# The order of the third tile's sums, the projection and the turn of k in a decayed linear attention

## The diff under test

On TensorE, `add_state(c, 2, 0)` and `inter(c, 2)` move ahead of `cumulate`, and `add_state(c, 2, 1)` and `intra(c, 2)` move ahead of `project` and `turn_k`. On VectorE the statistics of the group ahead move in front of q and those of the second norm behind the decays, and `ms` moves behind the division of the sums. On GpSimd the first norm's block moves ahead of the second norm's. No instruction is added or taken away.

```diff
@@ block.tensor, in a step @@
                 if new:
                     make_k(n)
+                if cur:
+                    add_state(c, 2, 0)
+                    inter(c, 2)
+                if new:
                     cumulate(n)
...
                 if cur:
-                    add_state(c, 2, 0)
-                    inter(c, 2)
+                    add_state(c, 2, 1)
+                    intra(c, 2)
                 if old:
                     project(m)
                 if new:
                     turn_k(n)
-                if cur:
-                    add_state(c, 2, 1)
-                    intra(c, 2)
                 if new:
                     scores(n, 0)
@@ block.vector, in a step @@
                 if cur:
                     copy_state(c, 0)
-                if 0 <= e < N_GROUPS:
-                    dve.wait_ge(s_h2, e + 1)
-                    statistics(stat2[e % GROUPS], mv2[e % GROUPS], ve2[e % GROUPS], s_st2, e, h2[e % GROUPS], LN_EPS)
+                if ahead and cur:
+                    dve.wait_ge(s_hload[a % H_RING], loaded(a))
+                    statistics(stat[ar], mv[ar], ve[ar], s_stat, a, h[a % H_RING], LN_EPS)
                 if new:
                     dve.wait_ge(s_qe, n + 1)
                     dve.scalar_tensor_tensor(q[r][:, :], eq[r][:, :], 1.0, xqk_ps, ALU.min, ALU.max).then_inc(s_q, 1)
...
                     dve.reciprocal(er[r][:, :, :], eu[r][:, :, :]).then_inc(s_lam, 1)
-                if ahead:
+                if ahead and not cur:
                     dve.wait_ge(s_hload[a % H_RING], loaded(a))
                     statistics(stat[ar], mv[ar], ve[ar], s_stat, a, h[a % H_RING], LN_EPS)
+                if 0 <= e < N_GROUPS:
+                    dve.wait_ge(s_h2, e + 1)
+                    statistics(stat2[e % GROUPS], mv2[e % GROUPS], ve2[e % GROUPS], s_st2, e, h2[e % GROUPS], LN_EPS)
...
-                if old:
-                    dve.wait_ge(s_osq, m + 1)
-                    dve.tensor_scalar(ms[mr][:, :], ss[mr][:, :], 1.0 / D, RMS_EPS, ALU.mult, ALU.add).then_inc(s_ms, 1)
                 if cur:
                     copy_state(c, 2)
                     dve.wait_ge(s_nd, TILES * (c + 1))
                     dve.reciprocal(rden[c % GROUPS][:, :, :], nd_he[:, :, :, E]).then_inc(s_on, 1)
...
+                if old:
+                    dve.wait_ge(s_osq, m + 1)
+                    dve.tensor_scalar(ms[mr][:, :], ss[mr][:, :], 1.0 / D, RMS_EPS, ALU.mult, ALU.add).then_inc(s_ms, 1)
@@ block.gpsimd, in a step: the block `if ahead:` (rn, xn) moves in front of the block `if done:` (rn2, sc2, y) @@
```

More of the change, by code:

```diff
@@ L783, in _ @@
                 er_, mr, ar = e % GROUPS, m % GROUPS, a % GROUPS
+                if ahead:
+                    pool.wait_ge(s_stat, 3 * a + 3)
+                    pool.tensor_tensor(rn[ar][:, 0, :], ve[ar][:, 0, :], minus_half[:, :], ALU.pow).then_inc(s_ln, 1)
+                    pool.wait_ge(s_ln, 3 * a + 1)
+                    pool.tensor_tensor(rn[ar][:, 1, :], ve[ar][:, 1, :], rn[ar][:, 0, :], ALU.mult).then_inc(s_ln, 1)
+                    pool.wait_ge(s_ln, 3 * a + 2)
+                    for j in range(TILES):
+                        ins = pool.tensor_scalar(xn[ar][:, j, :], h[a % H_RING][:, j, :], rn[ar][:, 0, j:j + 1],
+                                                 rn[ar][:, 1, j:j + 1], ALU.mult, ALU.add)
+                    ins.then_inc(s_ln, 1)
                 if done:
@@ L796, in _ @@
                     ins.then_inc(s_y, 1)
[L797 to L806, removed]
                 if old:
```

## What the kernel has to compute

```python
h = concatenate([tok(x), txt], axis=1)                 # (16, 576, 128)
xn = layernorm(h)
q, k, v = split(xn @ qkv_w.T + qkv_b)                  # 8 heads of 16
q = (elu(q) + 1) / 4;  k = elu(k) + 1
log_l = log(0.9 + 0.1 * sigmoid(xn @ decay_w.T + decay_b))
c = clip(cumsum(log_l), -50, 50)
kd, qd = k * exp(-c), q * exp(c)
out = (qd . cumsum(kd v)) / (qd . cumsum(kd) + 1e-6)
out = out @ out_w.T + out_b
h = h + out * rsqrt(mean(out * out) + 1e-8) * norm_scale
result = h + layernorm(h)                              # the last block, as the kernel computes it
```

## Where the time went without the edit

| | before |
|---|---|
| median of 3 runs | 298.14 us (296.5 to 298.57) |
| the profiled execution, its own time | 298.77 us |
| its span | 297.0 us |
| mean granted TensorE clock | 0.968 of full speed |
| TensorE matmul busy | 263.5 us, 89% |
| TensorE weight load busy | 207.6 us, 70% |
| VectorE busy | 186.2 us, 63% |
| GpSimd busy | 168.6 us, 57% |
| ScalarE busy | 145.1 us, 49% |
| chain that ended last, by engine | PE 53%, DVE 24%, ACT 11%, POOL 6% |

### Profiler output for the unedited kernel

The page is one execution under the profiler, slowest core; times in us unless marked ns, Lnnn a source line. Parts: engine busy times, 40 slices in busy tenths (PEclk is TensorE's granted clock), DMA queues, the critical chain, the costliest instruction groups (busy, mean ns, idle before and its releaser), DMA issues.

```text
span 297.0 us, 13635 instructions
## 1 busy us (share of the span) xinstructions
PE 263.5 (89%) x5750; PEld 207.6 (70%) x5750; DVE 186.2 (63%) x839; ACT 145.1 (49%) x419; POOL 168.6 (57%) x326
## 2 busy tenths in 40 slices
PE   0788899999999999999999999999999999999630
PEld 0443678877877887877788787778877787787520
DVE  2263374767766766776767678676767767766331
ACT  3115335555556555555646555554565555555210
POOL 6030331577557657755765766577567657753563
PEclk9999799999999999999999999999999999999955
DMA  5700010121121122122212221221231122101111
GB/s 184 193 0 7 23 55 22 39 83 50 44 75 55 52 62 83 40 62 69 67 47 55 83 58 41 68 70 37 63 84 55 51 64 82 43 24 49 30 29 26
DMA packets 26305, 17.26 MB, mean 58 GB/s; under 512 B 3458, under 2 KB 25602, under 8 KB 26244
## 3 DMA queue, kind: packets, MB, share of 16 engines
q1 hardware_dynamic: 26244, 16.38, 19.4%
HBM read 6.47 MB, written 4.72 MB: 38 GB/s over the span
## 4 chain that ended last, share of the span: by engine, by line
PE 53%; DVE 24%; ACT 11%; POOL 6%; issue 3%; DMA 1%; POOLq 0%; SPq 0%; ACTq 0%; DVEq 0%
ACT sq L594 7%; PE bankS L336 6%; PE bankN L390 5%; PE bankT L427 5%; PE bankST L411 5%; PE bankX L462 5%; PE bankX L466 4%; PE bankT L438 4%; PE bankN L374 4%; PE bankV L454 4%; DVE stat L653 4%; DVE on L755 3%; POOL h L811 3%; DVE tt L762 3%; POOL rr L809 3%
## 5 line engine op out<-in xcount | busy, mean ns | idle before, releaser
L559 ACT ACTIVATE A<-bankS 128x512 f32<-128x512 f32 x72 | 43.0, 598 | 52.2 <-PE bankS L341 52.2
L390 PEld LDWEIGHTS bankN<-vp,A 64*64 64x64 f32 x2304 | 50.0, 134 | 3.0 <-issue 1.2
L390 PE MATMUL bankN<-vp,A 64*64 64x17 f32 x2304 | 52.0, 205 | 0.0
L336 PE MATMUL bankS<-qbd,k 64*64 64x256 f32 x576 | 51.9, 396 | 0.0
L411 PE MATMUL bankST<-vp,ktok 64*64 64x68 f32 x512 | 42.9, 234 | 0.0
L799 POOL TENSOR_TENSOR rn<-ve,minus_half 128x3 f32<-128x3 f32 x24 | 21.0, 876 | 37.3 <-DVE ve L661 37.3
L786 POOL TENSOR_TENSOR rn<-ve,minus_half 128x3 f32<-128x3 f32 x24 | 20.7, 862 | 34.0 <-DVE ve L661 34.0
L811 POOL TENSOR_TENSOR h<-h,tt 128x384 f32<-128x384 f32 x24 | 24.1, 1005 | 23.5 <-DVE tt L762 23.5
L653 DVE BATCH_NORM_STATS2 stat<-h 128x6 f32<-128x128 f32 x144 | 31.2, 272 | 6.3 <-POOL h L811 6.3
L411 PEld LDWEIGHTS bankST<-vp,ktok 64*64 64x64 f32 x512 | 30.6, 133 | 6.0 <-issue 2.7
L804 POOL TENSOR_SCALAR xn<-h,rn 128x128 f32<-128x128 f32 x72 | 31.8, 455 | 2.5
(11 more groups left out here) (120 smaller groups left out, 533.4 us busy)
## 6 DMA issues: line engine op xcount, KB each, us to landing
qbd<-q SPq DMA_DIRECT2D x96, 48.0 KB, 1.9
result<-y SPq DMA_DIRECT2D x48, 96.0 KB, 2.4
h<-in_txt SPq DMA_DIRECT2D x32, 96.0 KB, 2.6
h<-in_txt SPq DMA_DIRECT2D x16, 64.0 KB, 2.6
pix<-in_patches SPq DMA_DIRECT2D x1, 512.0 KB, 6.1
h<-himg SPq DMA_DIRECT2D x7, 64.0 KB, 1.9
pix<-in_patches SPq DMA_DIRECT2D x1, 384.0 KB, 4.8
wts<-in_weights SPq DMA_DIRECT2D x1, 324.0 KB, 4.5
```

What stands on the lines that cost most here:

```text
L336: pe.matmul(sc_ps[C * half:C * half + C, hh, :], k[r][ch, x0:x0 + C], qbd[r][ch, :, x0:x0 + C], start=True, stop=False, skip_group_check=True)
L390: mm = pe.matmul(nd_ps[C * hh:C * hh + C, half, c0:c0 + W1E], A[j][tok, hh, h4, :], vp[r][tok, j, HB * hh + h4, :], start=False, stop=(h4 ...
L559: act.activation(A[j][:, :, :, :].rearrange("p b h l -> p b (h l)"), sc_ps, ACT.Relu).then_inc(s_A, 1)
```

## Timing with the edit

The changed kernel takes 330.13 us (median of 4 runs, 323.86 to 334.16) against 298.36 us before (4 runs, 296.5 to 298.62).

The account below looks back on a forecast made before the run. The prediction took TensorE, busy for 89% of the span, to bound the kernel. A delay of +0.55 us less a gain of 0.3 us gave +0.25 us a group, +6 us over 24 groups: 304 us, 8 times in 10 between 292 and 310.

Parts of the forecast that it names:

- TensorE's order: On TensorE, projection and turn of k behind the third tile's sums: later `ktok` and turn of x, net +6 us.
- The delay: Squares, `ktok`, turn of x and opening of the sums all move later by 0.5 to 0.65 us a group.
- The gain: Two small TensorE waits, for the decays and for `on` at the sums' opening, shrink: 0.2 to 0.3 us a group.
- the sum: Per group, +0.55 us of delay less 0.3 us of gain: +0.25 us; over 24 groups +6 us, 304 us.
- The other order on VectorE and GpSimd: Keeps q and decays from waiting for h2; worth little, as TensorE reaches make_k later than q; no size given.
- The strongest rival: Copy of k has more slack; earlier `on` and filled wait bring 0.3 us a group: 291 us; over 1% faster, 0.27.

## Looking back

### Why the time rose by 9% where 2% was forecast

The main cause of the measured outcome is a cycle between SyncE's in-order queue and the reordered norms. The queue stores `y` of an old group and behind it loads h of a new one. The change put the new group's statistics first on VectorE and `xn` ahead of `y` on GpSimd, so that `y` waits for the load, and the next load waits for `y`: four turns read from the trace took 11.2 to 13.5 us, and the mean step of the profiled execution 11.9 us, where a step took 10.4 us before. With the load issued ahead of the store and all else of the change kept, the kernel took 301.2 us (300.1 to 302.7) instead of 330.1 us (323.9 to 334.2); the same exchange in the kernel before changed nothing that its runs can tell (ratio 1.0026, 0.9981 to 1.0070).

**TensorE's order costs time.** The prediction said that putting projection and turn of k behind the third tile's sums delays the squares, the copy `ktok` and the next turn of x, for +6 us. That held, in its terms too: TensorE's order alone (with the later `ms`) took 302.9 us against 298.3, +4.6 us, and the matmuls of the next turn of x waited 7.5 us in all for `ktok`, where they had not waited at all. The delay was put at 0.5 to 0.65 us a group; in one step the projection began 2.18 us behind k's matmuls instead of 1.63, 0.55 us later, and 0.49 us later on the mean of 21 steps. The gain was put at 0.2 to 0.3 us; the sums were opened 0.45 us behind the turn of x instead of 0.75 in that step, and 0.25 us earlier on the mean. Together that is +0.24 us, where the sum had +0.25 us.

**The other order on VectorE and GpSimd was called worth little.** This is the step that failed. It stood in the sum at nothing; by itself, with SyncE as it was, it took the kernel from 298.3 to 333.2 us (327.7 at the least). The prediction looked only at what VectorE's new order takes away (q waiting for h2) and weighed that against TensorE. It did not ask what the moved statistics wait for, nor who waits for the delayed `y`. Both answers were to be had ahead of the run: the statistics of the group ahead wait for a load, and that load stands in SyncE's stream behind a wait for `y`. In the trace before:

```profile
156.28 1.53 SPq L237 DMA_DIRECT2D h<-in_txt  x2
...
159.71 0.30 DVE L668 TENSOR_TENSOR S<-bankST,cst 128x136 f32<-128x136 f32 x1 [0.24 <-PE bankST L411]
...
162.68 0.61 DVE L653 BATCH_NORM_STATS2 stat<-h 128x6 f32<-128x128 f32 x3
```

The load was issued from 156.28 to 157.81 us and lands 2.6 us after its issue (the page's median), and the statistics that need it began at 162.68 us: some 2 to 3 us of slack, an estimate from these rows. VectorE's move takes the statistics to the head of the step, about 160.0 us, directly behind the copy of the state, which about uses the slack up. GpSimd's move then puts `y`, and so the store and the next load, behind 2.6 us of `rn` and `xn`, and a wait for the load follows in most turns (17 such waits between 40 and 315 us, 32.1 us in all). With the order of VectorE and GpSimd changed, TensorE's kept and the load ahead of the store, the kernel took 297.1 us. So the two moves together cost and gain nothing measurable once the queue's order is right; what the prediction left out is the queue. Without the cycle the whole change took 301.2 us, near the 304 us of the sum.

**The range.** 292 to 310 us was built of slips of a few tenths of a microsecond per group. It had no term for a new cycle, and the cycle added 1.5 us to the mean step (11.9 less 10.4). The strongest rival that it named (291 us, faster) lay on the wrong side.

**The clock fell too, and what it cost stays open.** While TensorE waited for q and the state (S) behind the late statistics, its granted clock fell. Busy time and clock of the changed kernel in two stretches of 2 us (columns: stretch, length, busy us of PE, PEld, DVE, ACT, POOL, clock, DMA share, GB/s):

```profile
106.00:108.00 2.00, 0.90 (x19) 0.64 (x20) 1.86 (x11) 0.77 (x2) 1.99 (x4) 0.94 0.20 74
108.00:110.00 2.00, 2.00 (x47) 1.96 (x45) 1.39 (x6) 0.25 (x1) 1.82 (x6) 0.50 0.08 29
```

and two rows of its timeline there:

```profile
107.16 0.34 PE L411 MATMUL bankST<-vp,ktok 64*64 64x68 f32 x4 [1.04 <-DVE S L669]
...
109.71 1.49 PE L438 MATMUL bankT<-wts,oT 128*128 128x128 f32 x6
```

The engine is busy for 0.90 of 2.00 us, and then the grant is 0.50, the lower of its two levels, 1.2 GHz in place of 2.4 GHz. At that level the six matmuls of a projection take 1.49 us (from 109.71), against 0.83 us at 155.67 in the kernel before. The Trainium skill, page "TensorE: Matmul & The Clock Gate", section "HAM oscillation — how this bites in real kernels", describes a kernel in which waits on DMA put the array back to 1.2 GHz again and again. This trace agrees that waits can do that, though here TensorE waits for VectorE, 1.04 us at 107.16, and VectorE for the load. The mean grant was 0.929 against 0.968 before, and the same 5,750 matmuls were busy for 278.9 us against 263.5 us. How many of the 32 us are the clock's by itself isn't settled: no run kept the waits and held the clock. Three things speak against a large share. Of the changed kernel's four executions the fastest (323.9 us) had the lowest mean grant, 0.928. The turn from 163.21 to 175.72 us goes over loads, SyncE, VectorE and GpSimd without TensorE. With the whole change but GpSimd's order put back, the mean grants were 0.950 to 0.958 and the kernel still took 324.0 us, though there by another cycle.

### What to carry to other kernels

Before an operation is moved ahead on one engine, follow its wait to the end: if it waits for a load, find out behind what that load is issued, and whether that thing waits, over other engines, for the operation that is moved. Where an in-order queue both stores results and loads inputs, issue the load ahead of the wait for the result, if its buffer is free; it cost nothing here in the kernel without the cycle, and was worth 29 us in the one with it (24 us against the lower two of its four executions). Then follow the waits of the other engines in the same way: with `y` left ahead of `xn` on GpSimd, the moved statistics closed a second cycle without any load, and the kernel took 324.0 us. The Trainium skill, page "Perfetto Trace Analysis", section "DMA Optimizations", suggests assigning one engine to inputs and another to outputs; exchanging the two on the same queue was enough here, and two queues weren't tried.

### What the runs showed of the hardware

The busy share of DMA gave no warning: the 16 engines were busy for about 19% of the span before and 17% after, on the one queue that carries the loads, and the median from issue to landing of the text loads of h was 2.6 us before, and 2.8 us (96 KB) and 2.4 us (64 KB) after. Inside one chain the same kind of load took 3.75 us and then 2.44 us, and in a cycle that difference of 1.3 us goes straight into the length of a turn.

The times also spread more while the cycle was closed: the kernel before ran between 296.5 and 298.6 us (19 later executions between 294.4 and 299.9), the changed one between 323.9 and 334.2 us, with mean grants of 0.928 to 0.947 over its four executions, and with the load ahead of the store it ran between 300.1 and 302.7 us, with grants of 0.962 to 0.968. Why they spread wasn't tried.
